# Two units behind each middle norm computed on uncentred activations, the mean taken off at evacuation

## The edit

The first unit behind norm 1 and behind norm 2 is computed on h as it is, for blocks 0 to 6 ahead of the statistics' matmuls and for block 7 between them; the second follows the statistics. The tile of h has a spare column, which is set to ones, so that the unit's 258th column is the row sum of its weights. VectorE's evacuation of these four units is two passes: mean times row sum minus product, and that times -1 and rstd. For norm 1 h is not centred at all (u1 has just these two units); for norm 2 it still is, for units 2 to 7. The quantization step that stood between u1's evacuations moves to the middle of the FFN, the one before them moves behind both.

```diff
     for m in range(KR):
-        put(("u1", m), 1)
+        put(("u1", m), 1 if m == 0 else 0)
     for f in range(NF):
-        put(("ffn", f), 0 if f == NF // 2 else 1)
+        put(("ffn", f), 1)
...
+    UNCENTRED = 2
+    CENTRED = (1, 1, 2, 3)
...
# GpSimd
-        centre(1)
-        for m in range(KR):
-            steps("u1", m)
+        steps("u1", 0)
...
# VectorE, layer_norm
-            v.tensor_tensor(centred(n)[:, 0:4], hT[:, 0:4], ps[:, SUM, 0:T][:, None, :].to_broadcast((P, 4, T)),
-                            ALU.subtract).then_inc(sem["c_low"], 1)
+            if n != 1:
+                v.tensor_tensor(centred(n)[:, 0:4], hT[:, 0:4], ps[:, SUM, 0:T][:, None, :].to_broadcast((P, 4, T)),
+                                ALU.subtract).then_inc(sem["c_low"], 1)
...
+        def normed(kind, m, out):
+
+            bank = unit_bank(kind, m)
+            v.scalar_tensor_tensor(out, ln[:, 0], bank[:, T:T + 1], bank[:, 0:T], ALU.mult, ALU.subtract)
+            v.drain()
+            return v.scalar_tensor_tensor(out, out, -1.0, r, ALU.mult, ALU.mult)
...
-            v.wait_ge(sem["unit_ready"], U[kind, m] + 1)
+            v.wait_ge(sem["unit_ready"], U[kind, max(m, UNCENTRED - 1) if kind == "wl" else m] + 1)
             x = unit_bank(kind, m)[:, 0:T]
-            if kind == "wl":
+            if kind == "wl" and m < UNCENTRED:
+                x = act[:, m % 2]
+                normed(kind, m, x)
+                v.drain()
+            elif kind == "wl":
                 v.tensor_tensor(act[:, m % 2], x, r, ALU.mult)
...
         for m in range(KR):
-            steps("u1", m)
             v.wait_ge(sem["unit_ready"], U["u1", m] + 1)
-            v.tensor_tensor(pT[:, m], unit_bank("u1", m)[:, 0:T], r, ALU.mult).then_inc(sem["unit_dve"], 1)
+            normed("u1", m, pT[:, m]).then_inc(sem["unit_dve"], 1)
+        steps("u1", 0)
...
# TensorE
+        def uncentred(kind, m, ks, before):
+
+            w = chunk_wait(pe, kind, m)
+            if ks[0] == 0:
+                pe.wait_ge(*emptied(U[kind, m] - len(UNIT)))
+            for k in ks:
+                pe.wait_ge(*emptied(U[before, k]))
+                last = pe.matmul(unit_bank(kind, m)[:, 0:T + 1], w[:, P * k:P * k + P], h_and_one[:, k],
+                                 start=k == 0, stop=k == KD - 1)
+            if ks[-1] == KD - 1:
+                last.then_inc(sem["unit_ready"], 1)
...
             pe.matmul(ps[:, SUM, 0:T], ones[:], hT[:, KD - 1], start=False, stop=True).then_inc(sem["stat_done"], 1)
+            if n < 3:
+                uncentred(("u1", "wl")[n - 1], 0, (KD - 1,), NORMED[n])
...
                 weights_of(m)
+                if m == KD - 1 and n < 3:
+                    uncentred(("u1", "wl")[n - 1], 0, range(KD - 1), kind)
                 if m == KD - 1:
                     column_means(n)
+                if m == KD - 1 and n < 3:
+                    uncentred(("u1", "wl")[n - 1], 1, range(KD), kind)
...
         layer("wo", square_layer("wo", "wo", oT), 1)
-        rank_unit = square_layer("u1", "u1", yT, 1)
         for m in range(KR):
             turns("u1", m)
-            rank_unit(m)
...
+        last_unit = square_layer("wl", "wl", yT)
+
+        def wl_unit(m):
+
+            if m == UNCENTRED:
+                pe.wait_ge(sem["c_low"], CENTRED[2])
+                pe.wait_ge(sem["c_high"], CENTRED[2])
+            if m >= UNCENTRED:
+                last_unit(m)
```

More of the change, by code:

```diff
@@ L338, in tower @@
     hT = h_by_sequence[:].rearrange("p k b w -> p k (b w)")[:, :, 0:T]
+    h_and_one = h_by_sequence[:].rearrange("p k b w -> p k (b w)")
     yT = mem.sb("yT_t", [P, KD, T])
@@ L1036, in _ @@
         v.memset(V[:, :, :, HD], 1.0).then_inc(sem["v_ones"], 1)
+        v.memset(h_and_one[:, :, T], 1.0)
         for m in range(KD):
@@ L1483, in product @@
                 elif norm is not None and k % 4 == 0:
-                    pe.wait_ge(sem["c_high" if k else "c_low"], norm + 1)
+                    pe.wait_ge(sem["c_high" if k else "c_low"], CENTRED[norm])
                 last = pe.matmul(unit_bank(kind, m)[0:rows_, 0:T], lhs(k), rhs(k), start=k == ks[0], stop=k == ks[-1])
             last.then_inc(sem["unit_ready"], 1)
+        def uncentred(kind, m, ks, before):
[8 more added lines that the diff above has]
+                last.then_inc(sem["unit_ready"], 1)
         def column_means(n):
@@ L1701, in _ @@
         turns("v2")
-        layer("wl", square_layer("wl", "wl", yT, 2), 3)
+        last_unit = square_layer("wl", "wl", yT)
[5 more added lines that the diff above has]
+                last_unit(m)
+        layer("wl", wl_unit, 3)
         pe.wait_ge(*emptied(U["wl", KD - 1]))
         for half in range(2):
-            pe.wait_ge(sem["c_high" if half else "c_low"], 4)
+            pe.wait_ge(sem["c_high" if half else "c_low"], CENTRED[3])
             for b in range(NB):
```

## What the kernel has to compute

```
h = concat(cls, s4d(x))                       # 16 x 129 x 1024 (the kernel keeps 2 x 128 + 1 columns per core)
h = h + attention(layernorm(h))
h = h + ffn(layernorm(h))                     # U1 (1024 -> 256), V1 (-> 2 x 2752), silu * up, U2 (-> 256), V2 (-> 1024)
h = h + layernorm(h) @ W.T + b                # "wl"
h = h + mx_ffn(layernorm(h))                  # weights and inputs quantized in groups of 32
layernorm(x) = (x - mean) / sqrt(var + eps)
```

## Baseline

| | |
|---|---|
| median of 3 runs | 588.03 us |
| profiled execution, its time | 588.6 us |
| its span (core 2, the slowest) | 587.1 us |
| PE busy | 460.7 us (78%) |
| DVE (VectorE) busy | 452.3 us (77%) |
| POOL (GpSimd) busy | 259.0 us (44%) |
| ACT (ScalarE) busy | 182.4 us (31%) |
| chain that ended last, by engine | PE 34%, DVE 25%, DVEq 12%, issue 10%, DMA 8%, POOL 5% |

### One profiled run, no edit

The page is one execution under the profiler, slowest core; times in us unless marked ns, Lnnn a source line. Parts: engine busy times, 40 slices in busy tenths (PEclk is TensorE's granted clock), DMA queues, the critical chain, the costliest instruction groups (busy, mean ns, idle before and its releaser), DMA issues.

```text
span 587.1 us, 10369 instructions; the slowest of 8 cores (578.8 to 587.1 us)
## 1 busy us (share of the span) xinstructions
PE 460.7 (78%) x3054; PEld 382.5 (65%) x3054; DVE 452.3 (77%) x842; ACT 182.4 (31%) x396; POOL 259.0 (44%) x342
## 2 busy tenths in 40 slices
PE   0156658988899999968998788897799447998877
PEld 0145546877788888856876666685577326787745
DVE  4988778999788888856898689999469977277841
ACT  3744320543233333331222433342210006222210
POOL 3755701666744444423694456655625840000000
PEclk9977986997788888865997899999789875899989
DMA  6500001477997778733782286776607000000001
GB/s 174 170 0 1 4 1 36 130 228 245 246 189 199 172 185 172 192 92 99 214 235 83 89 253 226 239 233 211 205 27 222 28 1 1 2 2 1 2 18 55
DMA packets 37685, 71.62 MB, mean 122 GB/s; under 512 B 19968, under 2 KB 21248, under 8 KB 37632
## 3 DMA queue, kind: packets, MB, share of 16 engines
q1 hardware_dynamic: 37632, 70.98, 42.4%
HBM read 65.72 MB, written 1.05 MB: 114 GB/s over the span
## 4 chain that ended last, share of the span: by engine, by line
PE 34%; DVE 25%; DVEq 12%; issue 10%; DMA 8%; POOL 5%; ACT 4%; SPq 0%; ACTq 0%; POOLq 0%
PE ps L1485 17%; DVEq L769 7%; DMA quant<-wgu 4%; DVE quant L285 4%; DVE quant L281 4%; PE ps L1781 4%; PE ps L1603 3%; PE ps L1627 2%; DMA quant<-wd 2%; POOL quant L680 2%; PE ps L1614 2%; PE ps L1465 1%; DVE quant L267 1%; DMA ring<-v 1%; POOL mx_weights L542 1%
## 5 line engine op out<-in xcount | busy, mean ns | idle before, releaser
L680 POOL TENSOR_TENSOR quant<-quant 128x1024 f32<-128x1024 f32 (+1 forms) x67 | 123.8, 1847 | 9.9
L1485 PE MATMUL ps<-yT_t,ring 128*128 128x257 f32 x416 | 110.2, 428 | 2.2 <-DVE hT_t L1027 2.2
L1485 PEld LDWEIGHTS ps<-yT_t,ring 128*128 128x128 f32 x416 | 88.7, 218 | 17.7 <-issue 3.1
L285 DVE TENSOR_REDUCE quant<-quant 128x32 f32<-128x1024 f32 (+1 forms) x67 | 78.6, 1173 | 3.6 <-DMA quant<-wgu 2.6
L272 POOL TENSOR_SCALAR quant<-quant 128x32 int32<-128x32 int32 (+1 forms) x67 | 22.3, 333 | 132.3 <-DVE quant L267 131.3
L1485 PE MATMUL ps<-mx_weights,ring 128*128 128x257 f32 x256 | 67.0, 420 | 1.9 <-DVE mx_weights L990 1.0
L1485 PE MATMUL ps<-pz,ring 128*128 128x257 f32 (+1 forms) x208 | 55.4, 408 | 12.4 <-DVE pz L1089 4.5
L784 DVE TENSOR_TENSOR mx_weights<-quant,ps 128x1024 bf16<-128x1024 fp8e4 (+2 forms) x59 | 60.1, 1030 | 4.7
L281 DVE TENSOR_SCALAR quant<-quant 128x1024 fp8e4<-128x1024 f32 (+3 forms) x81 | 61.7, 762 | 2.6 <-POOL quant L680 1.3
L1485 PEld LDWEIGHTS ps<-mx_weights,ring 128*128 128x128 f32 x256 | 52.8, 212 | 11.3 <-issue 2.8
L1485 PEld LDWEIGHTS ps<-pz,ring 128*128 128x128 f32 (+1 forms) x208 | 40.7, 202 | 23.9 <-issue 17.8
(11 more groups left out here) (249 smaller groups left out, 840.4 us busy)
## 6 DMA issues: line engine op xcount, KB each, us to landing
quant<-wgu SPq DMA_DIRECT2D x43, 512.0 KB, 3.9
quant<-wd SPq DMA_DIRECT2D x16, 512.0 KB, 4.6
ring<-v SPq DMA_DIRECT2D x12, 512.0 KB, 6.6
ring<-wv SPq DMA_DIRECT2D x8, 512.0 KB, 11.3
ring<-wq SPq DMA_DIRECT2D x8, 512.0 KB, 4.5
ring<-wk SPq DMA_DIRECT2D x8, 512.0 KB, 4.3
ring<-wo SPq DMA_DIRECT2D x8, 512.0 KB, 3.9
ring<-wl SPq DMA_DIRECT2D x8, 512.0 KB, 5.2
```

Of the source, the lines that this page charges most:

```text
L285: return v.tensor_reduce(amax, x, AX.X, ALU.max, apply_absolute_value=True)
L680: pool.tensor_tensor(x, x, per_group(inverse), ALU.mult).then_inc(sem["q_scaled"], 1)
L1485: last = pe.matmul(unit_bank(kind, m)[0:rows_, 0:T], lhs(k), rhs(k), start=k == ks[0], stop=k == ks[-1])
```

## Forecast, written ahead of the run

VectorE was taken to set the pace around the first middle norm: 6.4 us saved, less 1.1 for a later mean and 1.0 for second passes, nets 4.3; norm 2 costs 1.3. 588.0 - 4.3 + 1.3 = 585.0 us, range 580.5 to 589.5.

## Measured

Faster: a run takes 0.63% less time than it did.

The changed kernel takes 584.82 us (median of 20 runs), the one before 587.86 us (20 runs). The ratio is 0.9937, 95% interval 0.9916 to 0.9958: 3.7 us less, between 2.5 and 4.9. In some executions of either kernel the cores of one die run at a lower clock and take longer; the ratios in this document leave those out, so they are not the quotients of the medians.

A forecast was written before the change was run, and what follows sets the result against it.

The forecast's parts named there:

- Centring taken off the path: At norm 1: VectorE's centring of the low half goes, 1.22 us, and the int32 row falls from 2.12 to 0.30, 1.8 us.
- No quantization step ahead of either evacuation: At norm 1: both evacuations precede quantization; a 3.4 us step fills the 4.4 us gate wait; second passes cost 1.0 us.
- The mean 1.1 us later: At norm 1: seven eighths of a unit, 3.2 us on TensorE, precedes the statistics, so the mean comes about 1.1 us later.
- The step between the evacuations "only moves": At norm 1: the 3.8 us quantization step between evacuations moves into the FFN, where VectorE is busy throughout; nothing gained.
- Norm 2 costs 1.3 us: At the second middle norm: no gain from its two early units; second passes and a later mean cost 1.3 us.
- The term for the second passes: At norm 2: the two early units cost a second pass each at evacuation, 1.0 us.
- The term for the statistics: At norm 2: 3.2 us of early work overruns TensorE's 2.46 us wait by about 0.7 us, some returned by higher clock.
- The way to end slower: Behind norm 2: half-clock TensorE takes 6 us, mean 3.6 us later; the FFN gives back 3.4 us; total 590.5 us.

## Afterwards

### Why the prediction was right, and where it was off

The forecast was 585.0 us, 3.0 less than 588.0; measured were 584.82, and 3.7 less by the ratio (2.5 to 4.9). The mechanism held, but several terms of the sum were off against each other, so that the medians agree to 0.2 us is in part luck.

**The main cause.** VectorE set the pace from the copy of the first middle norm's mean to the FFN's first product. One of the two quantization steps that stood there now lies in VectorE's wait for the first gate (4.4 us idle before), which costs nothing, and the other in the middle of the FFN. That order pays only if both rank units are ready when rstd is, and the uncentred units make them so. From the last residual of the attention's output layer to the last residual of the FFN the kernel before took 112.61 us and the changed one 108.66. With the order of the steps alone it was 112.09, since VectorE then waited for TensorE's second unit (3.14 us on four cores, where TensorE's clock had fallen in its pause, 1.38 on the four others); with the uncentred units alone 114.09, since the 4.4 us wait was back. So neither half gives the gain by itself (-0.5 and +1.5 us by the medians of eight cores, -1.6 and +0.8 by their means), and together they gain 3.95 (4.1 by the means). In whole kernels: 0.9984 (0.9955 to 1.0012) and 1.003 (1.0017 to 1.0043) of the time before, against 0.9937 for both. GpSimd's centring pass has to go too: with that pass alone put back, its result unread, the kernel took 588.15 us (0.9988 of the time before, 0.9961 to 1.0015), and next to nothing of the gain was left.

**Centring taken off the path: 3.0 us forecast, 2.8 measured.** The forecast took 1.2 us for VectorE's own centring of half of h and 1.8 for an int32 operation that no longer waits for GpSimd's pass. From the mean to rstd 9.31 us became 6.47 (7.06 where the mean came earlier, see below). GpSimd's pass did hold VectorE up: with that pass alone put back, the 0.30 us int32 operation took 2.12 us again, and the stretch from the last residual to rstd went from 8.54 to 10.27 us. That is the length it had in the kernel before, 10.23 us, so the 1.2 us are no term that stands by itself: taking VectorE's centring away gains nothing until GpSimd's pass is gone. The Trainium skill (SBUF — State Buffer, "SBUF: two separate sides") calls the port pair that VectorE and GpSimd share an exclusive lock, held for a whole instruction. By that rule the trace agrees: VectorE's waiting operation ended 0.15 us after GpSimd's pass, both behind the 2.2 us centring and behind a quantization product of 1.91 us.

**No quantization step ahead of either evacuation: 6.2 us forecast (3.4 and 3.8 for the steps, less 1.0 for the second passes), 5.8 measured.** From rstd to the FFN's first product 12.17 us became 6.34, and of the 4.4 us wait for the first gate 0.8 are left idle on core 1: the step fills the rest.

**The mean 1.1 us later: measured 1.14, and that agreement is luck.** In the changed kernel's profiled execution the mean came 2.06 us after the last residual instead of 0.92, as the median of very different cores: 1.4 us on two, 1.8 to 2.4 on the four on which TensorE had no pause at all from 290 to 310 us, and 4.8 on the two whose clock was lower (0.81). In the three other kernels with the early unit the medians are 1.38 to 1.58, so the early unit by itself costs about 0.5 us, half of the forecast. A later mean also cost less than it seems: where the mean comes early, VectorE's first tensor_scalar from SBUF to SBUF has to wait for GpSimd's last quantization product (1.02 us instead of 0.30), where it comes later it has to wait less (0.58). From the last residual to rstd it is 8.45 us either way, unless the mean comes more than about 2.1 us after the residual. This and the term before it therefore belong together: 10.23 us became 8.45, 1.8 less, where the forecast had 3.0 less 1.1.

**The step between the evacuations "only moves", 3.8 us: measured 3.2.** The FFN up to its last residual went from 90.67 to 93.90 us. VectorE's waits for transfers of pieces shrank beside it, from 1.3 to 0.8 us in the mean of the cores, so that part of the moved step fell into time that was idle.

**Norm 2 costs 1.3 us: 1.1 from end to end, and 0.6 against the changed kernel with norm 2 left as it was.** The term for the second passes was right: from rstd to the last residual of "wl" 39.07 became 40.19 us, 1.1 against 1.0 forecast; VectorE came to the first unit some 10 us after both were done. The term for the statistics was wrong in sign: forecast was a mean up to 0.7 us later, taken at 0.3 in the sum because a higher clock might return some. It came 0.4 us earlier (4.33 to 3.94 us after the last residual), since in TensorE's pause the granted clock had fallen to the lower level on four of the eight cores (two statistics matmuls in 1.09 to 1.20 us, 0.67 on the others) and the early unit fills the pause (0.60 us). But 0.36 us came on top between the mean and rstd (7.49 to 7.85): VectorE stands idle for 0.43 us before the last operation of rstd, and it did so as well with norm 2's half of the change undone. That kernel took 583.17 us (4 runs, ratio to before 0.9918, interval 0.9893 to 0.9944), and against it the traces put that half's cost at 0.6 us.

**The way to end slower did not come.** It had the early unit at half clock behind norm 2, 6 us long. Its 14 matmuls took 3.21 us, 0.23 each, as TensorE went into them without a pause. The time given for that case, 590.5 us, does not follow from its parts either: a mean 3.6 us later, second passes of 1.0 us and a gain at norm 1 of 0.9 instead of 4.3 make 591.7.

### What to carry to other kernels

When a busy engine waits for a chain that it starts itself, put what the chain needs first and the engine's other work into its wait; but look first at whether the other inputs of the chain are then ready, since here moving the quantization steps alone left VectorE waiting for TensorE's second unit. An algebraic detour (centring taken off at evacuation) pays where it removes a dependency on the path; at norm 2, where VectorE arrived long after the units were done, it only added passes. And count work on GpSimd by what it holds up on VectorE, not by its own slack: here removing VectorE's own centring was worth nothing as long as GpSimd's pass stayed.

### What the runs showed of the hardware

- One pass over SBUF of GpSimd holds up VectorE's instructions of two kinds: tensor_scalar from SBUF to SBUF (2.12 us instead of 0.30 beside a pass of 2.2 us) and scalar_tensor_tensor with two SBUF operands (1.38 us instead of 0.43 beside one of 1.91). A scalar_tensor_tensor of the same size with one operand in PSUM ran through it in 0.48. The second kind was not expected; in the kernel with the uncentred units alone, with a quantization step ahead of each evacuation, it made the way from rstd to the second evacuation 2 us longer than expected. The Trainium skill (SBUF — State Buffer, "Who interferes with whom") names both kinds, the second only against a GpSimd instruction that reads SBUF; GpSimd's products here read it, and the trace agrees.
- TensorE's granted clock fell in the pauses around norm 1. In the kernel before, TensorE stood idle several times there, and its first rank unit of 16 matmuls took 5.0 to 5.8 us there, where 16 such matmuls ahead of the norm took 3.70 on core 2. With the early unit in the pause both rank units took 0.23 us a matmul, on the cores whose clock ahead of them was 1.00.
- In all four kernels with uncentred units the last operation of norm 2's rstd starts after 0.43 us of idle that no release explains, and the mean-to-rstd stretch is 7.85 us; it is 7.49 in the two kernels without. It stayed with norm 2's own half of the change undone. VectorE has idle times of this kind in the kernel before as well (on core 1 0.43 to 0.45 us at 126, 177, 305, 353 and 524 us; in the changed kernel 0.36 to 0.43 us at 214, 381 and 426), and core 5 has them before the same instructions. They move with the program, and here one has come to lie on the path; what causes them is open.
- The last stage, from the copy of norm 3's mean to the end, has no change in it and yet took 109.1 to 114.0 us on cores of one or another of these executions. Differences of a microsecond are to be read from stretches, core by core, not from the spans.
